# Image loads of the gate stage: by channel part over 128 partitions, 512 KB each, in place of 1 MB over 64 neighbouring partitions

## The chip, the cores and the metric

The kernel runs on all 8 cores of one Trainium2 chip. Each core handles one image of the batch; nothing is exchanged between cores. The metric is the device time in microseconds (us) of the slowest core.

## What is computed

Two layers, one after the other, on `x` of shape (8, 512, 128, 128), float32. The first one (cut to what matters):

```python
x = conv_general_dilated(sx, w_down, (2, 2), padding 1, feature_group_count=256)   # 512 -> 256 channels, 128x128 -> 64x64
xx = x[0].reshape(256, 4096)                 # only image 0 sets the clusters, on every core
labels = kmeans(normalised xx, 8 clusters, 10 iterations)      # channels are the points
slabel = clusters renumbered by the spread of their mean image
v5 = einsum('bchw,ck->bkhw', x, one_hot(slabel) / count)       # mean image of each cluster
mu, var = two-component gaussian mixture fit of v5's pixels, 10 EM steps
y = sigmoid(sum over the two means, in the order of their variances, * w_conv)
pre_up = (1 + y[slabel]) * x
out = bilinear_up_x2(repeat(pre_up, 2, axis=1) * w_up) + sx
```

The second layer adds a bias, upsamples by 2 with a 12-tap filter in both directions, applies a leaky ReLU times sqrt(2), and downsamples by 2 with the same kind of filter. Output: (8, 512, 128, 128).

## The kernel before, in words

A core gets image 0 (`x_first`) and its own image (`x_own`), 512 x 128 x 128 floats each, 33.55 MB. The program has two blocks, one after the other.

**The gate stage (`clusters_and_means`, the first block).** Both images go through the grouped stride-2 convolution, first image 0, then the own one, each in 8 chunks of 8 output rows (16 input rows). A chunk `t` (0 to 15) lives in one of three buffers, `rows[t % 3]`, of shape 128 partitions x 4 parts x 17 row slots x 128. Input channel `256 a + 64 c + p` (`a` 0 or 1, `c` 0 to 3, `p` 0 to 63) stands on partition `64 a + p`, in part `c`. A chunk is loaded in two halves of 8 rows (`load_half(t, h)`, L257 to L264), each counted by its own semaphore `loaded[b][h]`. Row slot 0 holds the last row of the chunk before, copied by GpSimd (`copy_edge`, L297).

TensorE convolves a chunk with 9 groups of 8 matmuls (`conv_group`, matmul at L353). Each takes 64 partitions (`a`) of one part (`c`), so group 0 waits for whole halves. For image 0, transposes and a Gram matrix follow each chunk (L382, L391). Then come the k-means iterations (L419 to L434), and in their gaps the convolution of the own chunks 8 to 11 is done group by group; chunks 12 to 15 follow among the cluster means. Chunk 15 is convolved by halves, the last cluster means (L470) and their transposes (L479) end the block.

SyncE issues all DMAs of the block, in this order: small constants, then for each chunk the wait for a free buffer (`conv_mm`, L273), half 0, the wait for the edge copy (L276), half 1; the filter constants stand behind chunk 0; then `w_conv`, and last the 8 stores of the own convolution to `conv_dram` (L286), which the second block reads back.

**The second block (`mixture_and_resample`).** The EM steps run first (lines L939 to L1165), then the gate, then 256 channel pairs pass through bilinear lift, bias and the filters as matmuls (L961, L971, L983, L993). Its own image comes in again, in `img` tiles of 128 partitions (the image's rows), 16 channels each, whose sums and outputs need nothing from `rows`.

Of the kernel before, what the change touches and what calls it, by code (L numbers as in the profile page):

```python
# [31 lines left out]
CROWS = 8  # L32
CHUNKS = HO // CROWS
CHUNK_PX = CROWS * WO
SLOTS = 2 * CROWS + 1
PARTS = 4
PART_OUT, ROW_TILE = P // PARTS, 64
GROUPS = 9
ROW_BUFS = 3
# [54 lines left out]
def build(nc, x_first, x_own, w_down, w_conv, w_up, bias, up_filter, down_filter, consts, out):  # L94
    at = constants()[1]
    ctx = ExitStack()
    with ctx:
# [35 lines left out]
        def clusters_and_means(soh, data, own_px):  # L133

            with ExitStack() as own:
# [7 lines left out]
                rows = [sb(f"rows{i}", [P, PARTS, SLOTS, W]) for i in range(ROW_BUFS)]  # L143
# [57 lines left out]
                loaded = [[sem(f"loaded{b}_{h}") for h in range(2)] for b in range(ROW_BUFS)]  # L201
# [53 lines left out]
                @block.sync  # L255
                def _(sp):
                    def load_half(t, h):  # L257

                        k, b = t % CHUNKS, t % ROW_BUFS
                        src = (x_first, x_own)[t // CHUNKS].rearrange("(a c p) h w -> a p c h w", a=2, c=PARTS)  # L260
                        lo = 1 + CROWS * h
                        for a in range(2):
                            sp.dma_start(rows[b][ROW_TILE * a:ROW_TILE * (a + 1), :, lo:lo + CROWS, :],
                                         src[a, :, :, 2 * CROWS * k + lo - 1:2 * CROWS * k + lo - 1 + CROWS, :]).then_inc(loaded[b][h], 16)  # L264

                    with nc.allow_non_contiguous_dma(reason="a few small weights"):
                        for a in range(2):
                            sp.dma_start(taps_in[ROW_TILE * a:ROW_TILE * (a + 1)],
                                         w_down.rearrange("(a c m) i h w -> a (m i) c (h w)", a=2, c=PARTS)[a]).then_inc(consts_loaded, 16)
                    sp.dma_start(cst[:], consts[:, 0:n_small]).then_inc(consts_loaded, 16)  # L270
                    for t in range(ALL):
                        if t >= ROW_BUFS:
                            sp.wait_ge(conv_mm, t - ROW_BUFS + 1)  # L273
                        load_half(t, 0)
                        if t >= ROW_BUFS:
                            sp.wait_ge(edge_copied, edges(t - ROW_BUFS + 1))  # L276
                        load_half(t, 1)
                        if t == 0:
                            sp.dma_start(up_f[:], up_filter.rearrange("(o t) -> o t", o=1).to_broadcast([P, FT])).then_inc(small_loaded, 16)
                            sp.dma_start(down_f[:], down_filter.rearrange("(o t) -> o t", o=1).to_broadcast([P, FT])).then_inc(small_loaded, 16)  # L280
                            sp.dma_start(filter_at[:].rearrange("p k o -> p (k o)"), consts[:, n_small:n_small + 2 * UH]).then_inc(small_loaded, 16)
                    sp.dma_start(wc_all[:].rearrange("p k n -> p (k n)"), w_conv.rearrange("k n -> (k n)").rearrange("(o t) -> o t", o=1).to_broadcast([P, K * N])).then_inc(wc_loaded, 16)
                    for q in range(NQ):
                        sp.wait_ge(own_ready, 2 * CB * (q + 1))
                        for cb in range(CB):
                            sp.dma_start(conv_dram[cb * P:(cb + 1) * P, q * QPX:(q + 1) * QPX],  # L286
                                         own_px[:, cb, q * QPX:(q + 1) * QPX]).then_inc(conv_stored, 16)

                @block.gpsimd
                def _(pool):  # L290
                    def copy_edge(t):

                        b = (t - 1) % ROW_BUFS
                        pool.wait_ge(loaded[b][1], 16 * 2 * ((t - 1) // ROW_BUFS + 1))
                        if t >= ROW_BUFS:
                            pool.wait_ge(conv_mm, t - ROW_BUFS + 1)
                        nc.gpsimd.tensor_copy(rows[t % ROW_BUFS][:, :, 0, :], rows[b][:, :, SLOTS - 1, :]).then_inc(edge_copied, 1)  # L297

                    def filter_done(k, t):

                        return 1 + k * (2 * FT - 1) + 2 * t + 1

                    def add_tap(k, t):
                        acc = (up_t[:], down_t[:].rearrange("p j o -> p (j o)"))[k]
                        if t >= 3 or k and t:
                            pool.wait_ge(filter_step, filter_done(k, t - 2) if t >= 2 else filter_done(0, FT - 1))
                        nc.gpsimd.tensor_scalar(one_tap[t % 2][:] if t else acc, filter_at[:, k, :], float(t), (up_f, down_f)[k][:, t:t + 1],
                                                ALU.is_equal, ALU.mult).then_inc(filter_step, 1)
                        if t:
                            pool.wait_ge(filter_step, filter_done(k, t) - 1)  # L310
                            nc.gpsimd.tensor_tensor(acc, acc, one_tap[t % 2][:], ALU.add).then_inc(filter_step, 1)

                    for t in range(1, ALL):
                        if t % CHUNKS:
                            copy_edge(t)
                        if t == 1:
                            pool.wait_ge(small_loaded, 16 * 3)
                            nc.gpsimd.tensor_scalar(up_f[:], up_f[:], 2.0, None, ALU.mult).then_inc(filter_step, 1)
                            pool.wait_ge(filter_step, 1)
                        if t <= 6:  # L320
                            for i in range(4 * (t - 1), 4 * t):
                                add_tap(*divmod(i, FT))
                        if t == 6:
                            pool.wait_ge(filter_step, filter_done(1, FT - 1))
                            nc.gpsimd.tensor_copy(up_h[:], up_t[:]).then_inc(filter_step, 1)
                            nc.gpsimd.tensor_copy(down_h[:], down_t[:]).then_inc(filter_step, 1)
                            pool.wait_ge(filter_step, filter_done(1, FT - 1) + 2)
                            nc.gpsimd.tensor_tensor(up_l[:], up_t[:], up_h[:].bitcast(F32), ALU.subtract).then_inc(filter_step, 1)
                            nc.gpsimd.tensor_tensor(down_l[:], down_t[:], down_h[:].bitcast(F32), ALU.subtract).then_inc(filter_step, 1)
                    pool.wait_ge(filter_step, filter_done(1, FT - 1) + 4)  # L330

                @block.tensor
                def _(pe):
                    def conv_group(k, g, r_lo=0, r_hi=CROWS):

                        b, top = k % ROW_BUFS, k % CHUNKS == 0
                        kh, kw = (1, 2, 0)[g // 3], (1, 0, 2)[g % 3]
                        if g == 0:
                            for h in range(r_lo * 2 // CROWS, r_hi * 2 // CROWS):
                                pe.wait_ge(loaded[b][h], 16 * 2 * (k // ROW_BUFS + 1))  # L340
                            if r_lo == 0:
                                if k - 2 >= CHUNKS:
                                    pe.wait_ge(own_ready, 2 * (k - 1 - CHUNKS))
                                elif k >= 2:
                                    pe.wait_ge(xx_ready, 2 * (k - 1))
                        if g == 6 and not top:
                            pe.wait_ge(edge_copied, edges(k))
                        r0, w0, c0 = max(r_lo, int(top and kh == 0)), int(kw == 0), (1, 0, 1)[kw]
                        s0 = 2 * r0 + kh
                        for c in range(PARTS):  # L350
                            for a in range(2):
                                acc = bank[2 * (k % 2) + a].rearrange("p (r w) -> p r w", r=CROWS)
                                mm = pe.matmul(acc[PART_OUT * c:PART_OUT * (c + 1), r0:r_hi, w0:],  # L353
                                               conv_wts[ROW_TILE * a:ROW_TILE * (a + 1), c, 3 * kh + kw, :],
                                               rows[b][ROW_TILE * a:ROW_TILE * (a + 1), c, s0:s0 + 2 * (r_hi - r0) - 1:2, c0:c0 + 2 * (WO - w0) - 1:2],
                                               start=(g == 0), stop=(g == GROUPS - 1), skip_group_check=True)
                        if g == GROUPS - 1 and r_hi == CROWS:
                            mm.then_inc(conv_mm, 1)
# [902 lines left out]
```

## Time and profile before

| | |
|---|---|
| median of 3 runs | 1661.17 us (1660.74 to 1682.07) |
| the profiled execution | 1661.22 us; span of its slowest core, 7: 1659.2 us |
| spans of the 8 cores | 1653.1 to 1659.2 us |
| PE busy | 1453.4 us, 88% |
| DVE, ACT, POOL busy | 59%, 50%, 37% |
| HBM read, written | 106.14 MB, 37.75 MB |
| traffic of the DMA queues | 145.98 MB in 120621 packets |

The span runs from the first to the last instruction of a core. PE is TensorE, PEld its weight loads, DVE VectorE, ACT ScalarE, POOL GpSimd, SP or SPq SyncE and its DMA queue. The page cuts the span into 40 slices of 41.5 us each: a digit is the busy share in tenths, PEclk is the clock granted to TensorE in tenths of full speed, "DMA" is the mean busy share of the core's 16 DMA engines. Where an engine idles, "idle before <-releaser" tells what ended the idle time; "issue" means that nothing the profile shows was waited for. A packet's time overlaps with that of its neighbours, so a DMA share can be slightly above 1.

### The profile page before, as it was taken

What the parts mean: (1) busy time and instruction counts of PE and PEld (TensorE: products, weight loads), DVE (VectorE), ACT (ScalarE), POOL (GpSimd) and SP (SyncE); (2) the same over time, 40 slices, a digit from 0 to 9 for tenths busy, and PEclk for the clock granted to TensorE, in tenths of its full rate; (3) what the DMA queues carried; (4) which work ended last, traced back from release to release, by engine and by line L of the source; (5) the groups of instructions that cost most, each with busy time, mean ns of one, the idle gap of its engine ahead of it and who ended that gap; (6) DMA issues with size and microseconds to landing.
All of it is one profiled execution on the core that took longest, in us unless ns stands there. A gap on an engine that the chain in (4) does not pass through costs nothing.

```text
span 1659.2 us, 32578 instructions; the slowest of 8 cores (1653.1 to 1659.2 us)
## 1 busy us (share of the span) xinstructions
PE 1453.4 (88%) x11835; PEld 1243.1 (75%) x11835; DVE 985.5 (59%) x2059; ACT 823.8 (50%) x1683; POOL 612.3 (37%) x967
## 2 busy tenths in 40 slices
PE   3576796711399999999999999999999999999998
PEld 1233442310399999999999999999999999999998
DVE  1111341068666676666676667666667666766665
ACT  0000001011266666666666666666666666666665
POOL 1332000001244444444444444444444444444441
PEclk9788798855599999999999999999999999999999
DMA  9999999940022222221222222222222222222101
GB/s 186 216 217 219 218 203 218 244 122 0 0 55 55 55 55 61 76 70 55 55 57 66 55 55 55 60 74 73 55 56 56 67 55 55 55 59 74 48 27 39
DMA packets 120621, 145.98 MB, mean 88 GB/s; under 512 B 20624, under 2 KB 86160, under 8 KB 120464
## 3 DMA queue, kind: packets, MB, share of 16 engines
q1 hardware_dynamic: 120464, 143.90, 36.6%
q8 instruction: 96, 1.57, 0.4%
q14 instruction: 61, 0.50, 0.1%
HBM read 106.14 MB, written 37.75 MB: 87 GB/s over the span
## 4 chain that ended last, share of the span: by engine, by line
PE 73%; issue 3%; DVE 3%; ACT 0%; POOL 0%; DVEq 0%; POOLq 0%
PE bank L983 28%; PE twin L961 11%; PE bank L993 11%; PE bank L971 11%; PE twin L971 11%; PE bank L931 2%; DVE prod L1137 0%; DVE maha L1124 0%; DVE sums L1141 0%; DVE wdiff L1120 0%; ACT sq L1020 0%; DVE diff L1111 0%; PE bank L948 0%; POOL lift L904 0%; DVE top L1135 0%
## 5 line engine op out<-in xcount | busy, mean ns | idle before, releaser
L983 PE MATMUL bank<-down_t,leaky 128*128 128x128 f32 x4096 | 498.3, 275 | 0.2 <-DVE leaky L1199 0.2
L983 PEld LDWEIGHTS bank<-down_t,leaky 128*128 128x128 f32 x4096 | 479.1, 191 | 0.6 <-issue 0.3
L911 POOL TENSOR_TENSOR x_l<-x_sum,x_h 128x256 fp32r<-128x256 f32 x256 | 187.4, 732 | 683.5 <-ACT x_h L1041 683.5
L1199 DVE SCALAR_TENSOR_TENSOR leaky<-twin,slope_t 128x512 f32<-128x512 f32 x256 | 177.1, 692 | 309.7 <-ACT slope_t L1054 309.7
L1047 ACT ACTIVATE dn_h<-bank 128x512 fp32r<-128x512 f32 x256 | 153.4, 599 | 304.5 <-PE bank L983 304.5
L1206 DVE TENSOR_TENSOR up_l<-twin,up_h 128x512 fp32r<-128x512 f32 x256 | 177.0, 691 | 64.9 <-ACT up_h L1035 35.2
L1190 DVE SCALAR_TENSOR_TENSOR x_sum<-lift,coef,img 128x128 f32<-128x128 f32 x512 | 190.6, 412 | 0.0
L1035 ACT ACTIVATE up_h<-twin 128x512 fp32r<-128x512 f32 x256 | 153.2, 599 | 61.2 <-PE twin L961 57.9
L1199 DVE SCALAR_TENSOR_TENSOR leaky<-bank,slope_t 128x512 f32<-128x512 f32 x256 | 177.2, 692 | 0.6 <-ACT slope_t L1054 0.6
L1212 DVE TENSOR_TENSOR dn_l<-bank,dn_h 128x512 fp32r<-128x512 f32 x256 | 174.3, 681 | 1.6 <-ACT dn_h L1047 1.6
L1054 ACT ACTIVATE slope_t<-bank 128x512 f32<-128x512 f32 x256 | 153.4, 599 | 28.2 <-PE bank L971 0.7
L1054 ACT ACTIVATE slope_t<-twin 128x512 f32<-128x512 f32 x256 | 152.9, 597 | 26.4 <-PE twin L971 2.7
L961 PE MATMUL twin<-up_h,x_h 128*128 128x256 f32 x512 | 157.3, 307 | 2.7 <-POOL x_l L911 2.7
L993 PE MATMUL bank<-dn_h,down_h 128*128 128x256 f32 x512 | 145.2, 284 | 0.7 <-DVE dn_l L1212 0.7
L993 PE MATMUL bank<-dn_l,down_h 128*128 128x256 f32 x512 | 144.9, 283 | 0.0
L961 PE MATMUL twin<-up_h,x_l 128*128 128x256 f32 x512 | 144.6, 282 | 0.0
L961 PE MATMUL twin<-up_l,x_h 128*128 128x256 f32 x512 | 144.5, 282 | 0.0
L993 PE MATMUL bank<-dn_h,down_l 128*128 128x256 f32 x512 | 143.5, 280 | 0.0
L885 POOL TENSOR_TENSOR img<-img,bias_all 128x512 f32<-128x512 f32 x128 | 132.9, 1038 | 12.6 <-DMA img<-in_x_own 12.6
L353 PE MATMUL twin<-rows,conv_wts 64*32 64x512 f32 (+7 forms) x1296 | 86.2, 673 | 51.8 <-issue 29.7
L971 PE MATMUL twin<-up_h 128*128 128x512 f32 x256 | 122.2, 477 | 1.4 <-DVE up_l L1206 1.4
L353 PE MATMUL bank<-rows,conv_wts 64*32 64x512 f32 (+3 forms) x1296 | 84.0, 656 | 42.5 <-issue 25.0
(218 smaller groups left out, 2366.9 us busy)
## 6 DMA issues: line engine op xcount, KB each, us to landing
rows<-in_x_first SPq DMA_DIRECT2D x32, 1024.0 KB, 35.1
rows<-in_x_own SPq DMA_DIRECT2D x32, 1024.0 KB, 34.1
out<-res SPq DMA_DIRECT2D x64, 512.0 KB, 3.6
conv_dram<-own_px SPq DMA_DIRECT2D x8, 512.0 KB, 21.0
low<-conv_dram SPq DMA_DIRECT2D x32, 128.0 KB, 4.0
img<-in_x_own SPq DMA_DIRECT2D x32, 0.5 KB, 7.6
cst<-in_consts SPq DMA_DIRECT2D x1, 447.0 KB, 5.6
filter_at<-in_consts SPq DMA_DIRECT2D x1, 256.0 KB, 22.5
```

What stands on the lines that cost most here:

```text
L353: mm = pe.matmul(acc[PART_OUT * c:PART_OUT * (c + 1), r0:r_hi, w0:], conv_wts[ROW_TILE * a:ROW_TILE * (a + 1), c, 3 * kh + kw, :], rows[b] ...
L911: nc.gpsimd.tensor_tensor(x_l[u % 3][:], x_sum[u % 3][:], x_h[u % 3][:].bitcast(F32), ALU.subtract).then_inc(x_low, 1)
L961: mm = pe.matmul(u1_acc[:, i * UH:(i + 1) * UH], part[u % 3][:, i, :], filt[:], start=(n == 0), stop=(n == 2))
L971: mm = pe.matmul(u2_acc[k][:], filt[:, k * P:(k + 1) * P], part[u % 2][:], start=(n == 0), stop=(n == 2))
L983: mm = pe.matmul(d1_acc[u % 2][:, at:at + W], leaky[u % 2][k][:, i, j * P:(j + 1) * P], down_t[:, k, :], start=(k == j == i == 0), stop=(k ...
L993: mm = pe.matmul(d2_acc, filt[:, j, :], part[u % 3][:, j, :], start=(j == n == 0), stop=(j == 1 and n == 2))
L1047: nc.scalar.activation(dn1_h[u % 3][:].rearrange("p j w -> p (j w)"), d1_acc[u % 2][:], ACT.Copy).then_inc(d1_high, 1)
L1054: nc.scalar.activation(slope_t[k][:], u2_acc[k][:], ACT.Copy, scale=SLOPE * GAIN).then_inc(slope_out, 1)
L1190: ins = v.scalar_tensor_tensor(out=x_sum[u % 3][:, i, :], in0=lift[q % 2][:, n, :], scalar=coef[:, c:c + 1], in1=img[q % IMGS][:, 2 * n + ...
L1199: v.scalar_tensor_tensor(out=leaky[u % 2][k][:].rearrange("p i h -> p (i h)"), in0=u2_acc[k][:], scalar=GAIN, in1=slope_t[k][:], op0=ALU.m ...
L1206: v.tensor_tensor(up1_l[u % 2][:], u1_acc[:], up1_h[u % 2][:].bitcast(F32), ALU.subtract).then_inc(u1_low, 1)
L1212: v.tensor_tensor(dn1_l[u % 3][:].rearrange("p j w -> p (j w)"), d1_acc[u % 2][:], dn1_h[u % 3][:].bitcast(F32).rearrange("p j w -> p (j w ...
```

## The change

Each half chunk was loaded by 2 DMAs, one for each `a`: 64 partitions, 4 parts, 8 rows of 128 floats. It is now loaded by 4 DMAs, one for each part `c`: 128 partitions, one part, 8 rows. Every byte goes to the same place as before, in the same contiguous runs of 8 x 128 floats (4 KB) on both sides. The waits for a whole half count 4 DMAs in place of 2.

```diff
-                        src = (x_first, x_own)[t // CHUNKS].rearrange("(a c p) h w -> a p c h w", a=2, c=PARTS)
+                        src = (x_first, x_own)[t // CHUNKS].rearrange("(a c p) h w -> c a p h w", a=2, c=PARTS)
                         lo = 1 + CROWS * h
-                        for a in range(2):
-                            sp.dma_start(rows[b][ROW_TILE * a:ROW_TILE * (a + 1), :, lo:lo + CROWS, :],
-                                         src[a, :, :, 2 * CROWS * k + lo - 1:2 * CROWS * k + lo - 1 + CROWS, :]).then_inc(loaded[b][h], 16)
+                        for c in range(PARTS):
+                            sp.dma_start(rows[b][:, c, lo:lo + CROWS, :],
+                                         src[c, :, :, 2 * CROWS * k + lo - 1:2 * CROWS * k + lo - 1 + CROWS, :]).then_inc(loaded[b][h], 16)
...
-                        pool.wait_ge(loaded[b][1], 16 * 2 * ((t - 1) // ROW_BUFS + 1))
+                        pool.wait_ge(loaded[b][1], 16 * PARTS * ((t - 1) // ROW_BUFS + 1))
...
-                                pe.wait_ge(loaded[b][h], 16 * 2 * (k // ROW_BUFS + 1))
+                                pe.wait_ge(loaded[b][h], 16 * PARTS * (k // ROW_BUFS + 1))
```

The access patterns that the two forms give a DMA, outermost dimension first as [step, count] in floats, for the first load of chunk 0:

```
before  out rows0  [[8704, 64], [2176, 4], [1, 1024]]    in x_first  [[16384, 64], [1048576, 4], [1, 1024]]
after   out rows0  [[8704, 128], [1, 1], [1, 1024]]      in x_first  [[4194304, 2], [16384, 64], [1, 1024]]
```

The row `a`, `p` of the source can't become one dimension of 128, since 64 steps of 16384 are 1048576 and not 4194304.

On SyncE's queue, from the constants at the start of the first block to the `w_conv` load behind the last image load (shapes are those of the destination):

```order
 L270 DMA cst<-in_consts 128x894
-L263 DMA rows<-in_x_first 64x4x1024 x4
+L263 DMA rows<-in_x_first 128x1x1024 x8
 L279 DMA up_f<-in_L_conv_up_filter 128x12
 L280 DMA down_f<-in_L_conv_down_filter 128x12
 L281 DMA filter_at<-in_consts 128x512
-L263 DMA rows<-in_x_first 64x4x1024 x28
-L263 DMA rows<-in_x_own 64x4x1024 x32
+L263 DMA rows<-in_x_first 128x1x1024 x56
+L263 DMA rows<-in_x_own 128x1x1024 x64
 L282 DMA wc_all<-in_L_conv_w_conv 128x16
```

64 loads of 1 MB have become 128 of 512 KB in the same places; nothing else moved on this queue, and the order on TensorE, VectorE, ScalarE and GpSimd is the same in both kernels.

## Rows read from the trace of the kernel before

**Rows 1.** Page, part 2: the span in 40 slices
```profile
PE   3576796711399999999999999999999999999998
DMA  9999999940022222221222222222222222222101
```

**Rows 2.** Time order, SyncE's queue: start, length, line, DMA, count
```profile
2.81 3.57 SPq L263 DMA_DIRECT2D rows<-in_x_first  x4
...
7.47 0.64 SPq L280 DMA_DIRECT2D down_f<-in_L_conv_down_filter  x1
...
8.86 127.89 SPq L263 DMA_DIRECT2D rows<-in_x_first  x28
139.47 154.90 SPq L263 DMA_DIRECT2D rows<-in_x_own  x32
```

**Rows 3.** Time order, TensorE in image 0, TensorE and ScalarE at the end
```profile
18.47 6.55 PE L353 MATMUL twin<-rows,conv_wts 64*32 64x256 f32 x144 [18.47 <-DMA rows<-in_x_first]
...
149.12 10.58 PE L353 MATMUL twin<-rows,conv_wts 64*32 64x512 f32 x144 [6.12 <-issue]
159.63 1.09 PE L382 MATMUL bank<-cst,xx 128*128 128x128 f32 x8
160.56 2.78 PE L391 MATMUL bank<-xs_t 128*128 128x256 f32 x16
168.33 11.15 PE L353 MATMUL bank<-rows,conv_wts 64*32 64x512 f32 x144 [4.99 <-issue]
...
324.73 1.11 PE L353 MATMUL bank<-rows,conv_wts 64*32 64x256 f32 x16 [2.37 <-DMA rows<-in_x_own]
...
332.68 1.09 ACT L526 ACTIVATE own_px<-bank 128x512 f32<-128x512 f32 x2 [14.13 <-PE bank L353]
```

**Rows 4.** Busy time by stretch; then PEclk, DMA share, GB/s
```profile
20.00:130.00 110.00, 66.85 (x936) 30.58 (x928) 14.94 (x26) 10.47 (x25) 40.42 (x46) 0.80 1.04 214
...
180.00:300.00 120.00, 97.29 (x1136) 48.19 (x1134) 42.63 (x239) 12.54 (x28) 3.68 (x6) 0.87 1.02 213
```

**Rows 5.** DMA issues of the whole span: count, KB (img: one run), us to landing
```profile
DMA packets 120621, 145.98 MB, mean 88 GB/s; under 512 B 20624, under 2 KB 86160, under 8 KB 120464
...
rows<-in_x_first SPq DMA_DIRECT2D x32, 1024.0 KB, 35.1
rows<-in_x_own SPq DMA_DIRECT2D x32, 1024.0 KB, 34.1
out<-res SPq DMA_DIRECT2D x64, 512.0 KB, 3.6
conv_dram<-own_px SPq DMA_DIRECT2D x8, 512.0 KB, 21.0
low<-conv_dram SPq DMA_DIRECT2D x32, 128.0 KB, 4.0
img<-in_x_own SPq DMA_DIRECT2D x32, 0.5 KB, 7.6
cst<-in_consts SPq DMA_DIRECT2D x1, 447.0 KB, 5.6
...
taps_in<-in_L_conv_w_down SPq DMA_DIRECT2D x2, 9.0 KB, 3.0
...
wc_all<-in_L_conv_w_conv SPq DMA_DIRECT2D x1, 8.0 KB, 30.5
```

**Rows 6.** Busy time by stretch, at the end of the loads and behind
```profile
318.00:321.00 3.00, 3.00 (x109) 2.03 (x113) 0.00 (x0) 0.39 (x1) 0.00 (x0) 1.00 1.05 220
324.00:326.00 2.00, 1.11 (x16) 0.40 (x17) 0.00 (x0) 0.00 (x0) 0.00 (x0) 0.61 1.06 389
...
328.00:330.00 2.00, 2.00 (x55) 1.24 (x46) 0.00 (x0) 0.00 (x0) 0.00 (x0) 0.50 0.95 383
348.00:350.00 2.00, 0.30 (x2) 0.30 (x2) 1.65 (x3) 0.00 (x0) 0.00 (x0) 0.50 1.03 281
```

**Rows 7.** GB/s from 320 to 345 us, in 40 slices of 0.63 us
```profile
GB/s 210 211 230 234 324 352 420 393 380 315 334 413 400 413 387 354 275 164 118 52 26 0 26 269 387 131 7 197 400 288 95 72 82 138 167 127 212 178 107 129
```

## The prediction, made before the changed kernel had run

> **What bounds the kernel now.** I read the 40 slices of the page first [rows 1]. They show two kernels in one. In the first 8 slices, up to about 330 us, the DMA engines are full and TensorE is not; behind slice 12 TensorE is full and the DMAs are light. The change touches only the first part, so the question is when that part ends.
>
> It ends with the loads. From 20 to 130 and from 180 to 300 us the rate stands at 213 and 214 GB/s while TensorE is busy for 67 of 110 and 97 of 120 us [rows 4]. The loads' issues run with hardly a gap from 2.8 to 294.4 us [rows 2], and the last matmuls wait for the last of them: TensorE goes on at 324.73 us, released by an image load [rows 3]. 64 loads of 1048576 bytes are 67.1 MB; from 2.8 to 324.7 us that is 208 GB/s.
>
> Everything behind 324.73 us hangs on that landing: the last half chunk's convolution, the means, the stores to `conv_dram`, EM, the resampling. It takes 1659.2 - 324.7 = 1334.5 us. The profiled execution took 1661.2 us, 2.0 more than its span and the same as the median of the runs, so I use it without a correction.
>
> **The limit of the loads now.** Two rates stand side by side. With image loads to 64 partitions in flight the core moves 220 GB/s at a DMA share of 1.05; three to nine us later, with only stores of all 128 partitions left, it moves 383 to 389 GB/s at a share of 0.95 to 1.06 [rows 6], in the best slice 420 [rows 7]. The engines are equally busy and move nearly twice as much. So the 16 engines are not at their own limit during the loads: something shared by 64 neighbouring partitions is. The Trainium skill ("SBUF — State Buffer", Door 1) says the same: partitions 0 to 63 reach 8 of 16 ports, two transfers to the two halves serialize, and the asymptote is about 218 GB/s; the trace agrees with 220. That is the good side of the change.
>
> **What is removed and added.** 64 DMAs become 128; SyncE needs about 0.6 us to issue one that isn't held back (0.64 for a small one behind chunk 0 [rows 2]). 64 more are 38 us on a queue that is held back by the engines for most of the 292 us of its issues (64 loads, 4.5 us each) [rows 2]: hidden, in every case below. The 4 KB runs stay. Waits count to 64 in place of 32 and cost nothing. Nothing moves on another engine.
>
> **What the new shape does to the engines.** This decides. A DMA is dealt out to the 16 engines, and how it is cut depends on its shape. The trace lets me count: the DMAs of the span are 32 + 32 + 64 + 8 + 32 + 32 + 2 and seven single ones (from `cst` to `wc_all`), 209 [rows 5]. Of the 20624 packets under 512 bytes, the data of the small transfers are, by their shapes, 32 x 512 (`low`), 2 x 256 (`taps_in`), 2 x 128 (filters) and 128 (`w_conv`): 17280. 3344 are left, which is 209 x 16. So every DMA of before posts 16 ends: each ran on 16 engines. And each has 64 or 128 as the count of its outermost dimension on both sides. The new loads would be the only ones that don't: 128 on the side of `rows`, but 2 (the index `a`) on the side of the image, and the two can't be merged, as the patterns in the section on the change show. If the dealing goes along the outermost dimension of each side, a load can be cut only in 2 equal shares, `a` = 0 and `a` = 1. Then, if every load takes the same two, 2 engines move everything and 14 stand still; if the pair changed from load to load, loads in flight together would use several pairs, and the case would be nearer to rival A. Nothing in the trace of before has such a shape, so its rows neither show nor exclude this. What speaks for it is the layout of the pieces: both sides must be cut in the same number of shares, and 2 is the most that divides 2 and 128.
>
> The Trainium skill states exactly this rule ("DMA: Bandwidth & Descriptors", Why a DMA increments its semaphore by 16 and not by 1): the number of engines is the largest up to 16 that divides the counts of the outermost dimension that isn't 1 on both sides, and on SyncE's queue these are the lowest-numbered ones, so every load would use the same two. The same count of 16 in every DMA of before agrees with it; no row has yet tried it with a small count. By the other rule cited above, all 16 ports at once, the sum would be rival A's, 1596 us.
>
> **The sum.** Each of the two engines carries 67.1 / 2 = 33.55 MB. How fast is one engine by itself? From below: 218 GB/s / 16 = 13.6 GB/s, what each moved in the loads, but there they were held by what they share. From above: 420 / 16 = 26.3 GB/s, the best slice [rows 7]; the means over 2 us give 383 / 16 = 23.9 to 389 / 16 = 24.3 [rows 6]. Two engines working alone are disturbed less than 16, so I take the best slice: 33.55 MB / 26.3 GB/s = 1276 us. At 24.3 it is 1381, at 13.6 it is 2467. A load would be 262 KB for each engine, 10 us, far above the 0.6 us of its issue, so the two never run dry.
>
> Does something else interrupt the stream? A chunk takes 8 loads x 10 us = 80 us. A chunk's buffer is needed again when two more have landed, 160 us later, and its work on TensorE is 10.6 + 1.1 + 2.8 = 14.5 us [rows 3]. The worst place is k-means: chunk 8 is convolved between its iterations. But before, k-means and the first six own chunks together lay inside the 120 us from 180 to 300 [rows 4], and k-means waiting for chunk 8 only waits for the stream. So the work stays hidden, and the loads bound the block to the end; without this cover a gap would cost its own length. The filter constants, queued behind the first 4 MB, arrive near 80 us; GpSimd builds tables from them between its edge copies, and they are not needed before the second block. The other DMAs on these engines (constants, program loads) add some 3 us.
>
> First load issued at 2.8, its latency and the last landing's 2, streams 1276 + 3: the last half is there at 1284 us. Then the old 1334.5 us. The `conv_dram` stores queue behind the loads as before; six of them put 6 x 512 KB / 16 = 197 KB on each of the two late engines, 7.5 us, which lies beside the 9 us from the last landing to the last `own_px` (324.7 to 333.8) [rows 3]. If not, it costs 7.5 us at most. Span 1284 + 1334.5 = 2618 us, and with 2 us around it **2620 us**, 58% more than before.
>
> **Rivals.**
> - A, the opposite side: the loads are dealt to all 16 engines and reach what the 128-partition stores reach. At 383 GB/s they take 175 us and TensorE bounds the block. Image 0: seven chunks at a spacing of 19.2 us (149.12 to 168.33) fall to 14.5, 33 us; the first start at 18.5 comes some 7 earlier [rows 3]. Own image: TensorE idles 23 of the 120 us from 180 to 300 and a few more later [rows 4], say 25. In all 65: **1596 us**. It decides if the engines at work are 16 in place of 2. For it: the two rates [rows 6]. Against it: the outer count of 2.
> - B: 16 engines, but reads stay at the old rate because image memory, not the partitions, sets it. **1661 us**. Against it: 281 GB/s with reads of 256 and 512 byte runs at 348 us [rows 6].
> - C: 2 engines, and an engine alone is no faster than the 13.6 GB/s of the loads. 2467 + 5 + 1334.5 + 2 = **3810 us**. Against it: 24 GB/s an engine in the stores [rows 6].
>
> **How the numbers follow.** Forecast (2 engines, 20.9 to 27.2 GB/s each) 0.82, A 0.09, B 0.03, C or another rate far off 0.06. The forecast's own range: at 27.2 GB/s, eight times which is the 218 of the loads and more than any slice's sixteenth, 1234 us, so 2578, and 2560 if the tail shrinks a little; towards 13.6 I go half the way, to some 20.9 GB/s, 1605 us, so 2950. I give 2560 to 2950, which leaves out A, B, C and a little of the forecast: 0.2. Faster by over 2% 0.09, within 2% (about what a measurement here can tell from no change) 0.03, slower 0.88.
>
> **What would show it.** Right: in the stretch of the loads a DMA share of about 2 / 16 = 0.13 and about 53 GB/s; small packets fewer by 64 x 16 - 128 x 2 = 768, if only engines that are used post an end; chunks of image 0 some 80 us apart; TensorE waiting for `rows` loads before each; the last landing near 1284 us, and 1335 us from there to the end. Wrong in the step on the engines: a share near 1 and 300 GB/s or more. Wrong in the rate alone: 0.13 with another GB/s. Wrong in the cover: gaps in the stream around k-means.

## The result and the profile after

The changed kernel takes 2624.4 us (2623.87 to 2624.52, 4 runs), the kernel before 1660.95: ratio 1.5755, 95% interval 1.5628 to 1.5882. It is 58% slower. The forecast was 2620 us. In some executions the cores of one die show a lower granted clock and take up to 2% longer; the ratios and their intervals leave the clear cases out, the medians do not.

The page of the changed kernel, span 2622.3 us (65.6 us a slice), beside [rows 1]:

```profile
PE   0112022221322220111205999999999999999999
...
PEclk9555566665656555556657999999999999999999
DMA  1111111111111111111310222122212221222111
GB/s 54 56 53 53 52 53 53 53 53 53 52 53 53 53 53 52 53 53 53 114 45 14 56 69 61 53 59 69 62 49 64 61 69 43 69 61 69 43 53 33
DMA packets 119853, 145.97 MB, mean 56 GB/s; under 512 B 19856, under 2 KB 85392, under 8 KB 119696
```

For 19 slices the rate stands at 52 to 56 GB/s at a DMA share of one tenth, where it was 203 to 219 GB/s at nine tenths. TensorE is busy in short bursts, and its granted clock stands at 0.5 to 0.6 of full speed in most slices, where it was 0.7 to 0.9 before. What stands behind slice 20 looks as before. The bytes are the same (145.97 MB). The packets under 512 bytes fell from 20624 [rows 5] to 19856, by 768: 64 x 16 small packets that end a load became 128 x 2.

Stretches of the changed kernel; the last three numbers are the granted clock, the DMA share and GB/s, as in [rows 4]:

```profile
130.00:600.00 470.00, 81.31 (x992) 36.98 (x992) 18.38 (x30) 11.59 (x30) 42.70 (x49) 0.58 0.13 53
600.00:700.00 100.00, 30.12 (x249) 20.95 (x249) 16.55 (x73) 3.08 (x8) 0.00 (x0) 0.60 0.13 53
700.00:900.00 200.00, 43.64 (x464) 18.46 (x472) 15.31 (x103) 2.17 (x4) 1.84 (x3) 0.57 0.13 53
```

0.13 is 2 of 16 engines. The rate stays at 53 GB/s from image 0 through k-means (from about 660 to 900 us), so nothing interrupted the stream.

TensorE in order of time in the changed kernel, beside [rows 3], and SyncE's queue, beside [rows 2]:

```profile
168.69 9.65 PE L353 MATMUL bank<-rows,conv_wts 64*32 64x512 f32 x144 [74.10 <-DMA rows<-in_x_first]
...
568.60 11.02 PE L353 MATMUL twin<-rows,conv_wts 64*32 64x512 f32 x144 [66.21 <-issue]
...
648.58 10.30 PE L353 MATMUL bank<-rows,conv_wts 64*32 64x512 f32 x144 [65.32 <-issue]
...
1289.79 6.48 PE L353 MATMUL bank<-rows,conv_wts 64*32 64x256 f32 x144 [34.04 <-DMA rows<-in_x_own]
```

```profile
2.85 61.45 SPq L263 DMA_DIRECT2D rows<-in_x_first  x8
...
75.25 1.21 SPq L281 DMA_DIRECT2D filter_at<-in_consts  x1
76.51 548.28 SPq L263 DMA_DIRECT2D rows<-in_x_first  x56
624.83 641.08 SPq L263 DMA_DIRECT2D rows<-in_x_own  x64
```

Chunks 6 and 7 start 79.98 us apart (19.2 before), with 65 and 66 us of idle time ahead of them. The profile names a load as the releaser only for five of the waits and "issue" for the others; that these too are waits for loads is read from their length, which was 5 to 8 us in the kernel before. The last half chunk starts at 1289.8 us in place of 324.7, and from there to the end it is 1332.5 us (1334.5 before; the 2 us are gained ahead of the second block, which starts 10.5 us behind this point and not 12.5). The span grew by 963.1 us: 965.1 more ahead of this point and 2 less behind it.

### The profile page after: what moved, and what is told of

It is laid out like the page before. It is cut to its first block, busy times and chain, and to the rows that moved or that the text cites. A ratio compares the mean times of both kernels' runs of the same rounds, so it can differ in the third digit from the quotient of the medians.

```text
span 2622.3 us, 32642 instructions; the slowest of 8 cores (2617.6 to 2622.3 us)
## 1 busy us (share of the span) xinstructions
PE 1462.3 (56%) x11835; PEld 1245.3 (47%) x11835; DVE 985.1 (38%) x2059; ACT 823.0 (31%) x1683; POOL 611.5 (23%) x967
## 2 busy tenths in 40 slices
DMA packets 119853, 145.97 MB, mean 56 GB/s; under 512 B 19856, under 2 KB 85392, under 8 KB 119696
## 4 chain that ended last, share of the span: by engine, by line
PE 46%; issue 2%; DVE 2%; ACT 0%; POOL 0%; DVEq 0%; POOLq 0%
PE bank L983 17%; PE twin L961 7%; PE bank L993 7%; PE bank L971 7%; PE twin L971 7%; PE bank L931 1%; DVE prod L1137 0%; DVE maha L1124 0%; DVE sums L1141 0%; DVE wdiff L1120 0%; ACT sq L1020 0%; DVE diff L1111 0%; PE bank L948 0%; POOL lift L904 0%; DVE top L1131 0%
## 5 line engine op out<-in xcount | busy, mean ns | idle before, releaser
L353 PEld LDWEIGHTS bank<-rows,conv_wts 64*32 64x32 f32 x1296 | 27.0, 125 | 574.1 <-issue 509.3
L353 PEld LDWEIGHTS twin<-rows,conv_wts 64*32 64x32 f32 x1296 | 28.7, 131 | 566.2 <-issue 530.9
L297 POOL COPY rows<-rows 128x512 f32<-128x512 f32 x14 | 8.6, 611 | 1151.5 <-DMA rows<-in_x_own 636.8
L590 DVE TENSOR_REDUCE mn_q<-xx 128x1 f32<-128x512 f32 x16 | 10.9, 681 | 544.0 <-ACT xx L502 544.0
```

## The experiments

Each kernel ran beside the kernel before on the same chip (medians 1659.8 to 1660.4 us). Where an interval is given, it is of the ratio to it. Where none is given the kernel ran once, save the first kernel with 16 shares.

**How many shares: 2, 4, 8.** A share is the part of a load that one engine moves. If the outermost count of the image side sets the number of engines, other counts must give other rates, with the same partitions, bytes and size of load. Both kernels leave out that the channels then stand on other partitions, so their results are wrong, with the same work.

```diff
-  src = ....rearrange("(a c p) h w -> c a p h w", a=2, c=PARTS)
+  src = ....rearrange("(s c p) h w -> c s p h w", s=4, c=PARTS)      # and s=8
```

> The changed kernel with the image index cut as (s c p), s = 4 in place of 2: 128 partitions, 512 KB, source walked as 4 x 32 x 1024. Channels then stand on other partitions than the weights and outputs assume, so the values are of permuted channels; the work is the same. Theory: 4 engines of 26.75 GB/s (a load of the changed kernel occupied its two engines for 9.80 us, 262144 B each): 107 GB/s, DMA share 0.25, stream 627 us, time 2.8 + 627 + 5 + 1332.5 + 2 = 1970 us. Rival (the two-way split is fixed, by the halves of the partitions): 2624 us. Rival (the far step of 16 MB is what costs, not the count): between, without a rate that doubles.

> As the run with s = 4, now s = 8: source walked as 8 x 16 x 1024, channels permuted in the same way. Theory: 8 engines of 26.75 GB/s: 214 GB/s, DMA share 0.5, stream 314 us, time 2.8 + 314 + 4 + 1332.5 + 2 = 1655 us, the same as the kernel before, with half of its engines at work. If all 128 partitions helped beyond the count of engines, the rate would be above 216 GB/s; if one engine over 16 partitions were held by what held the 64-partition loads, it would be below, towards 109 GB/s and 1960 us.

Measured: 1986.6 us with 4 shares, 1679.9 us with 8. The same stretch, 110 to 160 us, in the kernels with 2, 4 and 8 shares:

```profile
110.00:160.00 50.00, 0.00 (x0) 0.00 (x0) 0.00 (x0) 0.00 (x0) 0.00 (x0) 0.50 0.13 52
```
```profile
110.00:160.00 50.00, 13.74 (x168) 6.17 (x168) 3.06 (x5) 1.94 (x5) 8.15 (x9) 0.64 0.26 106
```
```profile
110.00:160.00 50.00, 35.28 (x436) 17.48 (x416) 9.18 (x15) 5.80 (x15) 20.29 (x24) 0.86 0.52 211
```

Share and rate double with the count: 26 GB/s for each engine. The small packets count the engines once more. With 4 and with 8 shares the pages have

```profile
DMA packets 120109, 145.97 MB, mean 74 GB/s; under 512 B 20112, under 2 KB 85648, under 8 KB 119952
```
```profile
DMA packets 120621, 145.98 MB, mean 87 GB/s; under 512 B 20624, under 2 KB 86160, under 8 KB 120464
```

that is 19856 + 128 x 2 and 19856 + 128 x 6: 4 and 8 ends for each of the 128 loads in place of 2. Neither a fixed split by halves nor the far step in the image explains that. With 8 shares, half of the engines give nearly what 16 gave before. In the traces a 4 KB packet took 159 ns (median, 20 to 130 us) with 2 and with 8 engines at work, and 319 ns in the kernel before.

Both times were above the expected ones, by 17 and 25 us. An engine carries 26.3 GB/s in the stream and not the 26.75 that I had taken from a single issue, which makes 11 and 5 us. With 8 shares the slowest core also moved only 139 GB/s from 10 to 40 us, the other seven 182 to 199, and all of them 206 to 210 from 100 to 300 us. The other seven ended at 1668 to 1675 us, still above 1655. The cause of this rest stays open.

**Are they the same two engines?** The second half of each chunk is issued by ScalarE's queue.

```diff
-  load_half(t, 1)              # SyncE
+  load_half(nc.scalar, t, 1)   # ScalarE, 3 chunks ahead
```

> The changed kernel with the second half of every chunk issued by ScalarE's DMA queue, the first by SyncE's; two-way loads as before. Theory (both queues deal their shares to the same two of the 16 engines): DMA share 0.13, about 53 GB/s, last landing near 1290 us, time 2615 to 2640 us. Rival (another queue gets another pair of engines): 4 engines at work, about 105 GB/s, time near 1985 us, as in the run with 4 shares. ScalarE's evictions may be late by the time of its blocked issues, 10 us each; beside 80 us for a chunk that is hidden.

Measured: 2625.0 us, and from 110 to 160 us:

```profile
110.00:160.00 50.00, 0.00 (x0) 0.00 (x0) 0.00 (x0) 0.00 (x0) 5.12 (x6) 0.50 0.13 52
```

Two queues, one pair of engines. ScalarE was held by its issues for longer than expected, so that its first eviction began at 192.1 us, and as the time shows that cost nothing either. By the Trainium skill ("DMA: Bandwidth & Descriptors", Why a DMA increments its semaphore by 16 and not by 1) a DMA of SyncE's or ScalarE's queue that is cut for fewer than 16 engines takes the lowest-numbered ones. The trace agrees with that in that both queues together moved 52 GB/s at a share of 0.13; which two engines they were it does not show. The same section says that on GpSimd's queue the group of engines changes from load to load. So all loads went to GpSimd:

> The changed kernel with all image loads issued by GpSimd in place of SyncE, still cut in 2 shares by the index a. Theory (GpSimd's queue deals the shares of successive loads to other pairs of engines, SyncE's and ScalarE's always to the same two): several loads in flight use several pairs; DMA share 0.5 to 1, 150 to 380 GB/s, time 1600 to 1750 us with the cost of issues on GpSimd. Rival (a pair is fixed for every queue): DMA share 0.13, 53 GB/s, 2620 to 2640 us.

Measured: 1761.3 us. Stretch and packets of that kernel:

```profile
110.00:160.00 50.00, 27.46 (x320) 12.51 (x304) 6.12 (x10) 3.87 (x10) 21.84 (x27) 0.77 1.13 148
```
```profile
DMA packets 236333, 146.44 MB, mean 83 GB/s; under 512 B 136336, under 2 KB 201872, under 8 KB 236176
## 3 DMA queue, kind: packets, MB, share of 16 engines
q0 software_dynamic: 133120, 67.58, 27.0%
```

All engines are at work with the same shape of load, so on this queue the loads are not held to one pair. Whether each load took another pair or was cut into more shares, the trace does not tell. The engines moved only 148 GB/s on the slowest core, shown above, and 172 to 215 on the others in the same stretch. The packets tell a part of the reason. Of the 133120, in the trace, 16384 are the runs of 4096 bytes, as in the other kernels, and 116736 have 4 bytes: seven for each run and 16 for each load. They take 25% of the packets' time on the slowest core (20 to 130 us), and a 4 KB packet took 394 ns there, against 159 in the changed kernel and 319 in the kernel before. Why it took longer stays open. The time lies above the expected range by the slowest core alone: its span is 1759.0 us, those of the other seven are 1702 to 1722.

**Is it the shape or the size?** Each load of the changed kernel is cut in two by `a`, so that both sides have 64 outermost.

```diff
 for c in range(PARTS):
-    sp.dma_start(rows[b][:, c, lo:lo + CROWS, :], src[c, ...])
+    for a in range(2):
+        sp.dma_start(rows[b][ROW_TILE * a:ROW_TILE * (a + 1), c, lo:lo + CROWS, :], src[c, a, ...])
```

> The changed kernel with each load cut in two by the index a: 8 DMAs of 256 KB for a half chunk, 64 partitions and one part each, outermost counts 64 on both sides. The same bytes, runs and places. Theory (a DMA gets as many engines as the outermost counts of its two sides allow; here 16 again): back to the limit of 64 neighbouring partitions, DMA share near 1 and 215 to 220 GB/s, packets under 512 B more by 128 x 16 - 64 x 16 = 1024 than in the kernel before (21648), time 1655 to 1675 us. Rival S (loads of small size, one part each, are what is slow): slower still than the changed kernel's 2624 us, since the loads are half as large. Rival M (the image memory is slow when one part of both halves is read in turn): near 2624 us.

Measured: 1630.7 us, and over more executions 1630.4 us, ratio 0.9812 (0.9792 to 0.9833). The DMA share is 1.04 from 110 to 160 us, and the small packets of its page are

```profile
DMA packets 123694, 146.00 MB, mean 90 GB/s; under 512 B 23696, under 2 KB 89232, under 8 KB 123536
```

This is 16 ends for each load again: 256 loads and not 64 make 192 x 16 = 3072 more than before. The 21648 expected had counted 128 loads, which was wrong.

> The kernel of e1_64x256k again, timed in rounds: 1625 to 1636 us, 1.5 to 2% under the kernel before.

All 58% are gone with smaller loads of the same bytes: the size was not the cause. But the time is 25 us under the range that I expected, and 30 us under the kernel before. To see why, only the turn of the 256 KB loads was changed: four of one half of the partitions, then four of the other.

```diff
-for c in range(PARTS):
-    for a in range(2):
+for a in range(2):
+    for c in range(PARTS):
```

> As e1_64x256k, in which 256 KB loads took turns between partitions 0 to 63 and 64 to 127, but with the four loads of one half of the partitions first and then those of the other. Theory T (e1 gained 30 us because loads to both halves were in flight together and so not all engines wrote to the same half at once): 213 to 222 GB/s again and 1655 to 1665 us. Theory S (smaller loads come back sooner or are cut better, whatever their turn): 240 to 248 GB/s and about 1630 us, as in e1.

Measured: 1657.7 us, ratio 0.9988 (0.9977 to 0.9999). From 110 to 160 us, first with loads that take turns, then with four and four:

```profile
110.00:160.00 50.00, 37.86 (x474) 17.30 (x480) 7.62 (x13) 3.88 (x10) 10.94 (x14) 0.86 1.04 249
```
```profile
110.00:160.00 50.00, 39.84 (x490) 17.16 (x491) 6.31 (x11) 4.87 (x13) 19.05 (x23) 0.84 1.04 219
```

The turn is the gain, not the size: the rate rises from 219 to 249 GB/s when a load to partitions 0 to 63 is followed after 256 KB, and not after 1 MB, by one to 64 to 127 (on the eight cores 219 to 223 and 242 to 271 GB/s). That some engines then already write to the other half is my explanation of it, which no run shows by itself. The Trainium skill ("SBUF — State Buffer", "Can I just issue two DMAs to hit both halves?") reports 6% for two transfers at once to the two halves over a single one. Here both kernels load both halves, and the closer turn alone gives 14% in rate; the measurement decides for this kernel.

**What 128 partitions on 16 engines are worth.** This is rival A. In the first version part `c` holds 128 neighbouring channels, so that the image side is one dimension of 128; the outputs of the convolution move to other places in the result.

```diff
-  src = ....rearrange("(a c p) h w -> c a p h w", a=2, c=PARTS)
+  src = ....rearrange("(c q) h w -> c q h w", c=PARTS)
...
-  acc = bank[2 * (k % 2) + a]
-  mm = pe.matmul(acc[PART_OUT * c:PART_OUT * (c + 1), ...
+  acc = bank[2 * (k % 2) + c // 2]
+  part = 2 * (c % 2) + a
+  mm = pe.matmul(acc[PART_OUT * part:PART_OUT * (part + 1), ...
```

> 128 partitions and 512 KB for each load as in the changed kernel, but part c holds the 128 neighbouring channels 128 c to 128 c + 127, so the image side is one dimension of 128. Weights and the places of the convolution's outputs follow; everything is computed as before. Theory: 16 engines and all partitions: 340 to 400 GB/s while loads stream, then TensorE and the waits around k-means bound the block; the last landing 60 to 80 us earlier than in the kernel before, time about 1596 us (1580 to 1620). Rival S (512 KB loads to 128 partitions are slow by themselves): near 2624 us. Rival B (reads can't go faster than 218 GB/s on 8 cores): 1655 to 1665 us.

Measured: 1703.7 to 1706.6 us in three executions and 1722.5 in a fourth, slower than before. In each of them some cores had a lower granted clock (0.93 to 0.95, the others 0.96); in the profiled one six cores took 1680 to 1684 us and two 1702. Its small packets are 21648, 16 ends for each of the 128 loads, and the loads were fast: 301 GB/s from 20 to 50 us. TensorE wasn't:

```profile
20.00:50.00 30.00, 24.30 (x319) 10.77 (x312) 2.69 (x6) 2.73 (x5) 15.73 (x18) 0.89 0.97 301
```
```profile
119.90 19.01 PE L354 MATMUL bank<-rows,conv_wts 64*32 64x512 f32 x144
```

A chunk's convolution took 16.4 us at full clock and 19.0 at 0.8 of it, where it took 10 to 11 [rows 3], at a mean clock of 0.8 to 0.9 [rows 4]. I put it down to neighbouring matmuls that write to one bank of PSUM, the memory in which matmuls leave their sums, and reordered them:

```diff
-for c in range(PARTS):
-    for a in range(2):
+for i in range(PARTS):
+    for j in range(2):
+        a = j
+        c = i % 2 + 2 * ((i // 2 + j) % 2)
```

> As e2_16shares, with the 8 matmuls of a tap in an order in which neighbours, which take different halves of the partitions, write to different banks of PSUM (in e2 both wrote to one, and a chunk's convolution took 16.4 to 19.0 us of TensorE in place of 9.9 to 11). Everything is computed. Theory (in e2 the loads were fast and the convolution's matmuls ran one after the other because of the shared bank): conv of a chunk 10 to 12 us, DMA above 300 GB/s while buffers are free, first image done at 135 to 150 us in place of 183, block's end near 280 us in place of 337, time 1590 to 1610 us. Rival (the matmuls are slower because the operands of fast loads disturb them, not for the bank): conv stays at 16 to 19 us, time 1700 us.

Measured: 1687.1 us, ratio 1.0159 (1.0142 to 1.0176). Its cores took 1678 to 1686 us, as the six at the higher clock did in the kernel before this one, so the order of the matmuls gained nothing; the lower time comes from the clock of its slowest cores. The convolution of a chunk still takes 16.4 us:

```profile
120.71 16.54 PE L356 MATMUL bank<-rows,conv_wts 64*32 64x512 f32 x144
```

Six of eight neighbouring pairs write to different banks in this order, two of eight in the other. The duration did not move, so this theory fell. The next one: a matmul of 64 rows and 32 columns occupies one of 8 places of the array, given by the half of the partitions it reads and the quarter it writes. Before, `a` and `c` gave all 8. In the last two kernels the quarter is `2 (c % 2) + a`, so half 0 writes only to quarters 0 and 2, half 1 to 1 and 3: 4 places with two matmuls each. Two runs test it. One puts the outputs there in the kernel before, whose loads stay; the other keeps all 8 places with 128-partition loads, by giving part `c` every fourth pair of channels:

```diff
-  src = ....rearrange("(a c p) h w -> c a p h w", a=2, c=PARTS)
+  src = ....rearrange("(m c i) h w -> c m i h w", c=PARTS, i=2)
```

> The kernel before with its own loads (64 partitions, 1 MB), but the convolution's outputs placed as in e2: bank c // 2, quarter 2 (c % 2) + a. Channels are permuted against the weights' order. Theory (the place on the array costs, not the loads): the convolution of a chunk rises from 10 to 11 us to 16 to 19 us of TensorE, a chunk of image 0 needs 20 to 23 us in place of 14.5, time 1695 to 1720 us. Rival (loads): conv stays at 10 to 11 us and the time at 1660 us.

> Part c takes every fourth pair of channels (channel 8 m + 2 c + i on partition 2 m + i), so the image side is 64 x 2 x 1024: 16 shares, 128 partitions, 512 KB. Each half of the partitions still writes to all four quarters of its own bank, as before; the order of channels inside the results is undone where they are used (k-means' first points, the reading of `conv_dram`, the gate). Everything is computed. Theory (e2 and e8 lost because the 8 matmuls of a tap fell on 4 places of the array, a half of the rows by a quarter of the columns, two on each, and here they take all 8): conv of a chunk 10 to 11 us, DMA above 300 GB/s while a buffer is free, block's end 270 to 290 us in place of 337, time 1585 to 1610 us. Rival (operands from fast 128-partition loads slow the matmuls): conv 16 to 19 us, 1690 us. 32 more small DMAs and 3 more VectorE instructions cost under 2 us on the path.

The first leaves out the matching order of the weights, so its results are wrong, with the same work.

Measured: 1699.5 us for the kernel before with 4 places, and **1602.7 us, ratio 0.9632 (0.9591 to 0.9673), for the interleaved one: 3.7% less time than the kernel before**, 38.9% less than the changed one. A chunk's convolution, first with 4 places and slow loads, then with 8 places and fast loads:

```profile
131.28 16.42 PE L354 MATMUL bank<-rows,conv_wts 64*32 64x512 f32 x144
```
```profile
118.06 8.43 PE L352 MATMUL twin<-rows,conv_wts 64*32 64x512 f32 x144 [1.90 <-issue]
...
132.78 9.97 PE L352 MATMUL bank<-rows,conv_wts 64*32 64x512 f32 x144 [2.65 <-issue]
...
279.84 0.38 PE L938 MATMUL bank<-cst,soh 128*8 128x128 f32 x2 [0.74 <-PEq L135]
```

The loads are not what costs: with slow loads 4 places take 16.42 us, and with fast loads 8 places take 8.43. That it is the place is shown less strictly. With 4 places both halves of the partitions also write to each bank, and with 8 places each half has a bank of its own; no run has 8 places and shared banks. For the place speaks that the time doubles when the places are halved, and that it stayed at 16.4 us under both orders of the banks. The second block begins at 279.8 us in place of 337. Loads and TensorE of that kernel, 20 to 100 us:

```profile
20.00:100.00 80.00, 56.80 (x920) 28.25 (x920) 11.88 (x21) 8.54 (x20) 39.36 (x44) 0.87 0.97 308
```

All 16 engines read 308 GB/s into all partitions, 298 to 316 on the eight cores in the same stretch, against 214 before.

## Why the prediction was right

- **The engines.** The step that decided, 2 of 16 engines, held: a share of 0.13, 53 GB/s, 768 fewer small packets, each as written. No row of before showed it; it rested on the shapes and on the section cited. The kernels with 2, 4, 8 and 16 shares show it now in rate and in ends of loads, and ScalarE's queue shows that both queues share one pair. On GpSimd's queue the loads were not held to one pair, and 1761.3 us is nearer to rival A (1596) than to the forecast, as the prediction put it.
- **The rate of one engine.** Taken as 26.3 GB/s from the best slice of [rows 7]. A chunk puts 8 x 262144 bytes on an engine in 80.0 us: 26.2. The means over 2 us (23.9 to 24.3) would have been too low. No row decided between the two: that the best slice of 0.63 us came out within 1% is in part luck.
- **The cover.** K-means and the own convolution stayed hidden; the stream shows no gap. The mean granted clock of TensorE fell to 0.6 in this part, which the prediction did not speak of; a chunk's 14 us lie in 80, so it cost nothing.
- **The sum.** Last landing 1289.8 for 1284 us, tail 1332.5 for 1334.5 us: two small errors, 6 and 2 us, in opposite directions, and 4 of the 6 are the rate of 26.2 in place of 26.3. The stores cost nothing extra: the last `own_px` begins 6.6 us and the second block 10.5 us behind the start of the last half chunk, where it was 8.0 and 12.5. The upper end of the range has a slip: half the way from 27.2 to 13.6 is 20.4 GB/s and not 20.9, some 2990 us and not 2950. It bears on nothing here.
- **The rivals.** B fell: reads reach 308 GB/s. C fell: an engine by itself is twice as fast as its share in the old loads. A needs 16 engines and gave 1602.7 us where I had worked out 1596. Its 383 GB/s was too high: these loads moved 298 to 316. As TensorE was busy for 213 of the 260 us from 20 to 280, that made little difference. From the third on the chunks of image 0 came 14.3 us apart on average, as worked out (14.5), but the 7 us at the first start did not come: it was at 21.4 us and not ahead of the 18.5 of before.
- **What the prediction said of the good side.** The limit of 64 neighbouring partitions is real (219 GB/s with loads to one half at a time, 249 in turns, 308 to all 128), and the changed shape does reach all partitions. It left 14 engines idle for it.

## What to carry to other kernels

Look at the outermost count on both sides of a DMA, as the program has it after dimensions are merged. On SyncE's and ScalarE's queues a rearranged source that started with a dimension of 2 left 14 engines idle, though the load went to 128 partitions. Order the channels so that the DRAM side begins with a large count, as the 64 and 128 of the kernels here that used all 16 engines, and check that the matmuls behind still fall on all places of the array.

## What was not expected

- Loads of 256 KB that take turns between the two halves of the partitions move 249 GB/s, against 219 for the same loads four by four. That is 27 us, 1.6% of this kernel's time, for the order of two loops.
- Matmuls of 64 rows by 32 columns took 8.4 us a chunk on 8 places of the array and 16.4 us on 4, at full clock. Whether neighbours wrote to one bank or to two made no difference with 4 places.
- On GpSimd's queue each 4 KB run came with seven packets of 4 bytes, and the core moved 148 to 215 GB/s with all engines busy, against 308 with 16 shares on SyncE's queue.
- In the run with 8 shares one core moved 97 to 143 GB/s in its first 40 us, and 209 to 211 later. This stays open.
